# Eight-chunk graph layers: later stages and another order of ends for the last visits

### What is the reference?

```python
def _L0_gnn_ref(x, adj, h):
    return (1.0 - ALPHA) * (adj @ x) + ALPHA * h

def _L1_gnn_ref(values, adjacency, W, b):
    fc_sc = values @ W + b
    d = jnp.sum(adjacency, axis=1)
    d_inv_sqrt = 1.0 / (jnp.sqrt(d) + OVERFLOW_MARGIN)
    laplacian = adjacency * d_inv_sqrt[:, None] * d_inv_sqrt[None, :]
    return laplacian @ fc_sc

x = _layernorm(x + _L0_gnn_ref(x, adj, L0_gnn_h), axis=-1)
x = _layernorm(x + _L1_gnn_ref(x, adj, L1_gnn_W, L1_gnn_b), axis=-1)
```

### Which lines change?

Four stages of the LAST visits are moved back by one to three batches. The order of LAST visits is given by two lists: the first three visits run all but their newest chunk ahead, and the newest chunks (with which visits end) are then spread evenly among the chunks that remain, each visit's own chunks before its newest one. The moments of a visit also wait for those of the visit before.

```diff
--- before.py
+++ after.py
@@ -54,10 +54,10 @@
 LAST_SUM = 2
 LAST_ROWS = 2
 LAST_STATS = 4
-LAST_DEVIATION = 5
-LAST_SCALES = 6
-LAST_NORMALISE = 6
-LAST_STORE = 7
+LAST_DEVIATION = 6
+LAST_SCALES = 7
+LAST_NORMALISE = 9
+LAST_STORE = 10
 
 FIRST, MID, LAST = range(3)
 BANKS = 6
@@ -69,6 +69,11 @@
 
 
 LATE = {1: 6, 2: 4, 3: 2, 4: 1, 5: 1}
+
+
+
+HELD = ((4, 0), (4, 1), (5, 0))
+REST = ((2, 0), (5, 1), (2, 1), (6, 0), (3, 0), (6, 1), (3, 1), (0, 0), (7, 0), (0, 1), (7, 1), (1, 0), (1, 1))
 
 
 def chunk_order(i, chunks):
@@ -111,19 +116,22 @@
         else:
             steps += one + two
 
-    def last(r, half):
+
+
+    others, ready, taken = [], [], 0
+    for r, half in HELD + REST:
         done = [i for i, rows in MIDDLE.items() if r in rows]
         visits.append((LAST, r, half))
-        return [(len(visits) - 1, c, False) for c in range(done[0] if done else r, chunks)]
-
-
-    held = [last(r, half) for r in (chunks - 4, chunks - 3) for half in range(2)]
-    for visit in held:
-        steps += visit[:-1]
-    for visit, (r, half) in zip(held, ((chunks - 2, 0), (chunks - 2, 1), (0, 0), (0, 1))):
-        steps += visit[-1:] + last(r, half)
-    for r, half in ((2, 0), (2, 1), (1, 0), (3, 0), (3, 1), (chunks - 1, 0), (chunks - 1, 1), (1, 1)):
-        steps += last(r, half)
+        mine = [(len(visits) - 1, c, False) for c in range(done[0] if done else r, chunks)]
+        others += mine[:-1]
+        ready.append((len(others), mine[-1]))
+    ahead = ready[len(HELD) - 1][0]
+    steps += others[:ahead]
+    for k, (needs, newest) in enumerate(ready):
+        upto = max(needs, ahead + (len(others) - ahead) * k // (len(ready) - 1), ahead + taken)
+        steps += others[ahead + taken:upto]
+        taken = upto - ahead
+        steps.append(newest)
     return visits, steps
 
 
@@ -467,6 +475,8 @@
 
             def last_moments(f):
                 dve.wait_ge(last_turned, f + 1)
+                if f > 0:
+                    dve.wait_ge(last_stats_ready, f)
                 moments(last_nat[f % 2], last_meanvar(f), last_bn_ready, last_stats_ready, f)
 
             def last_scales(f):
```

### What did one profiled run look like?

One profiled execution on the slowest core, in us unless ns is written; L12 is line 12 of the kernel. 1 busy time (PEld: TensorE's weight loads), 2 busy tenths in 40 slices (PEclk: granted clock), 3 DMA queues, 4 the chain that ended last, 5 costly groups with the idle time before them and its releaser, 6 DMA issues.

```text
span 1526.0 us, 16316 instructions
## 1 busy us (share of the span) xinstructions
PE 1460.0 (96%) x6464; PEld 1201.4 (79%) x6464; DVE 1065.8 (70%) x1009; ACT 899.6 (59%) x947; POOL 44.3 (3%) x88
## 2 busy tenths in 40 slices
PE   5989999999999999999999999999999999997875
PEld 4768888888888888888888888888888888886664
DVE  5889977767676666555676766657666756987775
ACT  6787856656555555444565565545555545765655
POOL 0000000000000000000000000000000000000000
PEclk9999999999999999999999999999999999998988
DMA  9999988887887877666798888978887888997871
GB/s 372 351 336 371 373 304 309 320 289 280 296 282 251 283 243 251 228 242 234 238 337 278 325 295 283 332 256 294 304 285 257 303 273 307 389 386 298 313 273 42
DMA packets 65515, 445.80 MB, mean 292 GB/s; under 512 B 7840, under 2 KB 8096, under 8 KB 14240
## 3 DMA queue, kind: packets, MB, share of 16 engines
q1 hardware_dynamic: 59040, 423.78, 77.2%
q0 software_dynamic: 6400, 20.98, 3.6%
HBM read 434.24 MB, written 10.49 MB: 291 GB/s over the span
## 4 chain that ended last, share of the span: by engine, by line
PE 86%; ACT 5%; DVE 5%; issue 2%; DMA 1%; ACTq 0%; SPq 0%; POOLq 0%; POOL 0%; DVEq 0%
PE acc L764 56%; PE acc L773 28%; ACT high L540 3%; DVE low L383 3%; DMA x_raw<-in_x_dram 1%; PE nat L808 1%; ACT normed L608 1%; DVE bn L408 1%; ACT x_raw L527 1%; PE nat L782 0%; PE side L800 0%; DVE acc_sb L465 0%; ACT std L600 0%; DVE x_sum L370 0%; DVE acc L412 0%
## 5 line engine op out<-in xcount | busy, mean ns | idle before, releaser
L383 DVE TENSOR_TENSOR low<-adj_in,high 128x2048 fp32r<-128x2048 f32 x400 | 910.5, 2288 | 363.4 <-ACT high L540 359.8
L540 ACT CAST high<-adj_in 128x2048 fp32r<-128x2048 f32 x400 | 759.6, 1917 | 364.4 <-PE acc L764 279.4
L764 PE MATMUL acc<-high,x_split 128*128 128x512 f32 x2304 | 645.0, 399 | 47.3 <-ACT high L540 47.3
L764 PEld LDWEIGHTS acc<-high,x_split 128*128 128x128 f32 x2304 | 438.1, 192 | 143.8 <-issue 36.4
L764 PE MATMUL acc<-high,y_split 128*128 128x512 f32 x1792 | 501.4, 392 | 1.2 <-ACT high L540 1.2
L764 PEld LDWEIGHTS acc<-high,y_split 128*128 128x128 f32 x1792 | 336.5, 189 | 71.8 <-issue 2.0
L773 PE MATMUL acc<-low,x_split 128*128 128x512 f32 x1152 | 367.5, 394 | 0.0
L773 PE MATMUL acc<-low,y_split 128*128 128x512 f32 x896 | 294.8, 390 | 0.0
L773 PEld LDWEIGHTS acc<-low,x_split 128*128 128x128 f32 x1152 | 220.0, 191 | 47.0
L773 PEld LDWEIGHTS acc<-low,y_split 128*128 128x128 f32 x896 | 168.7, 188 | 35.4
L547 ACT ACTIVATE acc_sb<-acc,by_row 128x512 f32<-128x512 f32 x16 | 11.0, 688 | 56.2 <-PE acc L773 56.2
(11 more groups left out here) (58 smaller groups left out, 311.0 us busy)
## 6 DMA issues: line engine op xcount, KB each, us to landing
adj_in<-in_adj_dram SPq DMA_DIRECT2D x400, 1024.0 KB, 5.5
part_scratch<-normed POOLq DMA_DIRECT2D x19, 256.0 KB, 5.2
x_raw<-in_x_dram SPq DMA_DIRECT2D x8, 512.0 KB, 7.0
h_in<-in_L_gnn_h_dram POOLq DMA_DIRECT2D x16, 256.0 KB, 5.0
part_in<-part_scratch POOLq DMA_DIRECT2D x16, 256.0 KB, 6.2
out_dram<-normed POOLq DMA_DIRECT2D x16, 256.0 KB, 4.8
normed<-part_scratch POOLq DMA_DIRECT2D x8, 256.0 KB, 4.7
part_scratch<-h_in POOLq DMA_DIRECT2D x5, 256.0 KB, 6.6
```

Source lines behind the costliest of these rows:

```text
L383: nc.vector.tensor_tensor(low[:, t, :, :], adj_in[:, t, :, :], high[n % HIGHS][:, :, :].bitcast(F32), ALU.subtract).then_inc(low_ready, 1)
L540: nc.scalar.copy(high[n % HIGHS][:, :, :], adj_in[:, t, :, :]).then_inc(high_ready, 1)
L764: last = nc.tensor.matmul(to, split[:, k * BATCH + s, u, :], high[n % HIGHS][:, s, :], start=begins_here and s == 0 and u == 1, stop=False)
```

### What were the times without the change?

| what | value |
|---|---|
| median of three runs | 1529.09 us (1528.05 to 1529.67) |
| profiled execution, own time | 1528.09 us |
| its span in the profile | 1526.0 us |
| TensorE, matmul | 1460.0 us busy, 96% |
| VectorE | 1065.8 us busy, 70% |
| ScalarE | 899.6 us busy, 59% |
| DMA | 445.80 MB, mean 292 GB/s |

### Did it help?

The edit saved 3.2% of the run time.

The changed kernel takes 1479.97 us (median of four runs, 1479.06 to 1480.67) against 1529.07 us before (four runs as well, one more than above): a ratio of 0.9679, 95% interval 0.9662 to 0.9696, or 49 us less. The profiled execution has a span of 1477.9 us, 48.1 less than before.

A forecast was written before the change was run, and what follows sets the result against it. The prediction took a chain of ScalarE waits on VectorE as the old bound and the DMA as the new: 16 batches to 1332 us, 16 ends at about 10 us to 1492, 12 us more, span 1504; 1507 us, range 1498 to 1520.

The forecast's parts named there:

- this mechanism: Last 64 batches: ScalarE, in order, waits 42.2 and 11.1 us in 130 us for VectorE's shift and moments; most waits go.
- its mix of batches and ends: The 1400 to 1450 us stretch before, some twelve batches and four ends in 50 us, taken as three batches per end.
- the DMA as the bound, about 10 us per end: At the 16 ends the DMA needs 9.9 us each, or 9.5 at 384 GB/s; about 10 with small stalls.
- 1332 us: Forecast time when the 16 batches run ahead finish, at 2.6 us each, and the ends begin.
- the forecast span of 1504 us: Whole kernel: batches ahead to 1332 us, 16 ends to 1492, then about 12 us; time near 1507 us.
- the last end's chain: After the 16 ends, near 1492 us, the last end's remaining work takes about 12 us more.
- its stretch of before: 1400 to 1450 us before: four ends, VectorE working 35.24 us, TensorE 40.02 at clock 0.90, DMA share 0.79.
- The way to the other side: At each end, transposes wait for the later normalisation freeing their buffer: about 3 us net loss; chance of slower 0.05.
- its 1535 us: Forecast end if TensorE's waits at each end exceed ScalarE's freed waits by about 3 us.

### Why was the prediction right in direction and wrong in size?

**The main cause.** In the old kernel VectorE's scales and ScalarE's normalisation of an end stood in the same step. VectorE came to its part only after splitting the batch, so ScalarE idled about 3.3 us at each of 16 ends (53.4 us in all), and then VectorE and TensorE had no high part while ScalarE caught up. Moving normalisation two batches behind the scales ends this. With normalisation put back into the step of the scales (and the store right behind it), and all else as changed, the kernel took 1522.65 us, 42.7 of the 49 us lost; with normalisation one step behind the scales it took 1485.21, and two steps, as changed, 1479.97. The forecast named this mechanism, and it holds.

**Two parts, not additive.** The later stages alone gave 31 us (1498.04 us), the new order alone nothing (1529.92 us, ratio 1.0007 [0.9997, 1.0016]), both together 49. The order is worth 18 us only once the stages are late: it gives each end about three batches of room. Without it the transposes of an end wait for a normalisation that must free their buffer: with the later stages in the old order TensorE waited 13.2 us for that, its idle time was 12.8 us longer than in the changed kernel and its busy time 5.5 us longer, which is 18.3 of the 18.4 us of span. With the new order but four visits held ahead instead of three, and so the ends closer together, that wait was 13.7 us and the kernel took 1498.46 us. The forecast used the spread only to set its mix of batches and ends, and gave it no term of its own.

**The step that failed: the DMA as the bound, about 10 us per end.** The forecast had read the DMA as the limit wherever its share was 1.00, took 384 to 390 GB/s for its full rate, and so gave each end 9.5 us, 10 with small stalls. Measured were 8.71 us from end to end. The reading was wrong already for the kernel before: from 1290 to 1350 us no engine there waited for a load, the queue of loads waited 51.8 of 60 us for TensorE to free a buffer, and the chain of work that ended last was TensorE's alone. A batch came every 2.6 us because TensorE used one in that time (an estimate: 12 matmuls of 0.219 us, from 228 in 50.00 us). Counted as the forecast did, from 1332 us to the last sum at 1468.4 us, 16 ends took 136.4 us instead of 160, which is nearly all of the 26 us between the forecast span of 1504 us and the measured 1477.9; the rest is the last end's chain, 9.5 us instead of 12. The share does not say that the DMA is the limit: it stood at 1.00 with 390 GB/s before and at 1.01 with 408 and 420 after. With every output stored a second time, 4.2 MB more, the kernel took 1481.79 us, 1.8 us more, where about 10 were due if the DMA had bounded the stretch at about 400 GB/s. On this the Trainium skill's page "Perfetto Trace Analysis", section "Identifying the Most-Contended Engine", says to judge the DMA by its rate against the peak and not by occupancy, which with 16 engines misleads. That occupancy misleads the traces bear out, with 390 to 420 GB/s at a share of 1.00 to 1.01.

**What bounds it instead.** In the changed kernel TensorE is busy 100 of 100 us from 1350 to 1450 us at a granted clock of 1.00, is 95% of the chain that ended last there, and waits 1.1 us from 1290 us to the end; no engine waits for a load. The forecast gave TensorE no term per end, though the rows of before had one: 228 matmuls in 50.00 us are 0.219 us each, and an end has 36 of them in three batches and four transposes, at most 40 x 0.219 = 8.8 us. With 8.8 in place of 10 the same sum gives 1332 + 141 + 12 = 1485 us of span, much nearer to 1477.9. It was missed because the stretch with a full DMA also had a full TensorE (50.00 of 50.00 us), and only the first was taken for the limit. The margin is thin, though: VectorE is busy 97% of that time, and with every output stored twice ScalarE waited 7.1 us for loads.

**The clock.** Of the 48.1 us of span, 30.4 are idle time of TensorE that is gone and 17.6 are busy time, for the same matmuls. Weighted with the granted clock in steps of 0.25 us, the busy time from 1290 us on is worth 181.9 us at full clock before and 178.8 after. So 196.4 - 181.9 = 14.5 of the 17.6 us are the clock, and the cause of the other 3 stays open. The forecast had no term for the clock coming back: in its stretch of before TensorE worked 40.02 us for four ends at 0.90, 10.0 us per end, where an end now takes 8.71 us in all, at 1.00. In the old trace eight matmuls took 3.44 us right after a wait of 4.16 us, with a granted clock of 0.50 (1432 to 1434 us), which is the 1.2 GHz level; in the changed kernel, where TensorE is not idle, eight take 1.98 us at 1.00, the 2.4 GHz level. The Trainium skill's page "TensorE: Matmul & The Clock Gate", Part 1, section "What's actually happening", says that the throttled state is the default and that activity releases it; the traces agree, with those two numbers.

**The way to the other side.** The fear was that transposes would wait for a normalisation that stands behind them in the program, about 3 us per end. In the changed kernel this is 0.3 us in all. The fear was not empty: it is what the stages cost where three ends stand two batches apart each, 13.2 us at three ends with the later stages in the old order and 13.7 us with four visits held ahead, and the even spread is what avoids it. The forecast priced it for the spacing at which it does not occur, and its 1535 us does not follow from its own term: 3 us lost at each of 16 ends are 48 us, not the 6 us above the time before.

### What carries over to other kernels?

Where two in-order engines hand work to and fro beside a main stream, count how many main items lie between the stage that makes a value and the one that uses it: with none they take turns, one step gave 37 us here, a second a few more at most. Then look which buffers the later stage now holds longer, and give the ends room so that reuse comes after release. When idle time is to be removed, bound the new time by each engine's own work per unit at full clock, and do not take a DMA share of 1.00 for its limit: look whether any engine waits for a load, whether its rate still rises, and who else is full in that stretch.

### What did the runs show of the hardware?

The DMA share was 1.00 or 1.01 at 390, 396, 408 and 420 GB/s, so it says little above 390. At 390 and at 396 to 420 no engine waited for a load. Storing every output a second time, 4.2 MB more, left the rate where it was (421 GB/s at most) and made ScalarE wait 7.1 us for loads, which hints at a ceiling near there; none of the runs isolates it. With four visits held ahead, an idle time of 5.20 us on TensorE cost more than itself: the eight matmuls that followed the transposes took 3.74 us at a granted clock of 0.50, instead of 2.00 at 1.00.
